# An attention loop rebuilt: four units in flight, transposes by DMA, PSUM banks of their own

## The chip, the cores and the metric

One Trainium2 chip, one core of it. The metric is the device time of one execution of the whole program in microseconds, given as the median of several runs. TensorE, VectorE, ScalarE and GpSimd compute; SyncE (SP) issues the DMAs.

## What is computed

64 images with 128 text tokens each go through a tokenizer, one attention block (A) and one transformer block, whose first half of the batch (L) and second half (S) differ in gains and in which heads and channels are kept. All of it is float32 at the interface.

```
h = tok(x, W)                                 # (64, 36, 192): patches @ W.T
h = concat([h, txt], axis=1)                  # (64, 164, 192)
h = h + attn(layernorm(h))                    # inner layernorm with gains, W_qkv, 12 heads of 16,
                                              # q and k layer-normed per head, softmax, W_proj
h = h + ffn(layernorm(h))                     # attention + MLP of 768, erf gelu; first 32 of the batch plain,
                                              # the others weighted sums over three widths (192, 96, 64)
```

## The kernel before, in words

**Units.** The batch is cut into 32 pairs of sequences. A unit is one pair in one attention block: units 0 to 31 are kind A (the first block, with the tokenizer and the per-head norm of q and k), 32 to 47 kind L and 48 to 63 kind S (the attention of the second block). After them an MLP stage takes the 32 pairs again (`run_mlp`, lines 272 to 286). A unit has three chunks of rows: the text tokens of each sequence (128 rows each) and the two images' tokens together (36 rows at partition 0 and 36 at 64). Products are made of float16 high and low parts of the activations and weights, so each `split_product` (1227) is five matmuls and a bias matmul. q and k of a head are laid out as 64 columns (`qs`, `ks`): high part, low part, high part again, and columns for the negated row maximum.

**Passage of a unit.** The input is loaded (`load_unit`, 353), normed on VectorE (`x_stats`, `x_norm`), split into high and low parts (`x_high` on ScalarE, `lows` on GpSimd), and transposed on TensorE (`x_transposes`, 1270, through `transposes_rows`, 1235) into the banks TP, from which ScalarE copies it to `xt` (`rows_copy`, 598). `qk_product` and `v_product` follow. In kind A q and k are normed per head: `qk_square`, `head_variance`, `head_power` (ScalarE, Ln and Exp), `head_norm` (VectorE, with three small steps and two passes over q and k), `gain` (GpSimd). They are split (`k_high`, `q_high`, `k_low`, `q_low`) and transposed on TensorE (`transposes_heads`, 1245; `heads_copy` and `heads_copy_1` on VectorE at 1012 to 1020) into `qT` and `kT`. Then come twelve score tiles of three heads each, queries as rows, into the two banks SM (`max_scores`, 1346), from each of which VectorE takes the row maxima (`maxes`, 1022). `shift` (1031) writes them, negated, into q's columns, q is transposed again (`shift` of TensorE, 1363, copied half by VectorE and half by ScalarE at 665), and the scores are made a second time with keys as rows into the two banks SE (`exp_scores`, 1355). ScalarE exponentiates them from there (`exps`, 670). PV (`pv_first`, `pv_image`, 1383 to 1402) goes into the banks SM, is copied to `oT` (`o_copy`), transposed (`o_transposes`, 1404, into SE's banks), divided (`o_norm`), split (`o_high`, `lows`), transposed (`ou_transposes`, 1414), copied to `ou`, projected (`proj`, 1424, into SE's banks) and added to the residual (`adds`, 1051), then stored.

**Order.** Nothing is scheduled at run time. `run_steps` (246) calls `step(n, ...)` of each engine for n = -2 to 64; each engine has its own `step` with an order written out by hand, and semaphores join them. In step n the maxima and the exponentials are those of unit n, the output part is of n-1, the products and norms of n+1 and the input of n+2. TensorE's `step` (1434) puts the parts of n-1 and n+1 between the score tiles of n. SM holds the maxima's scores and then PV; SE holds the exponentials' scores and then o and the projection. So `max_scores(n)` waits for `s_ot` of n-1, and `exp_scores(n)` for `s_y` of n-1 and for `s_qm` (the shifted q copied). SP's queue only loads and stores.

## Time and profile before

| | us |
|---|---|
| median of 3 runs | 2505.75 (2501.44 to 2534.77) |
| profiled execution, its own time | 2539.27 |
| its span, first to last instruction | 2537.5 |
| mean granted TensorE clock in it | 0.916 |

The profile is one execution, 1.3% above the median. Times in its views are microseconds from the start of the span. PE is TensorE's matmuls, PEld its weight loads, DVE VectorE, ACT ScalarE, POOL GpSimd, SPq the issue of DMAs on SP's queue. L and a number is the line of the kernel; in a row, `out<-in` are the tensors, `[x <-y]` is idle time ahead of the instruction and what ended it. 1.8 us of the execution lie outside the span.

### The profile page before, as it was taken

To read this page: it belongs to the slowest core of one execution; us is meant where nothing else is said; L and a number is where in the kernel's file an instruction comes from. 1 tells how busy PE (TensorE), PEld (TensorE's weight loads), DVE (VectorE), ACT (ScalarE), POOL (GpSimd) and SP (SyncE) were. 2 spreads that over 40 slices of the span, in tenths; PEclk is the share of its full clock that TensorE was granted. 3 is DMA by queue.
4 is the path that set the end of the run, shared out by engine and by line. 5 is a ranking of instruction groups with operands and counts; after the bars stand their busy time and mean duration, and the time that the engine had idled before them with its cause. 6 is when DMAs were issued, how large, how long until landed. Compare 5 with 4: busy or idle time off the path is not lost.

```text
span 2537.5 us, 70748 instructions
## 1 busy us (share of the span) xinstructions
PE 2192.8 (86%) x26960; PEld 1501.9 (59%) x26960; DVE 1789.6 (71%) x4023; ACT 1454.4 (57%) x2786; POOL 802.2 (32%) x828
## 2 busy tenths in 40 slices
PE   4498988888888888989999999999999858788888
PEld 3255555555555555556666666666666546667777
DVE  5767677767777777776676676676676446679998
ACT  0356666656666665666556556556556434457777
POOL 1222222222222222222222222222222145566775
PEclk9889898979889888899999999999999778999999
DMA  2000000000000000000000000000000012221110
GB/s 88 5 15 20 19 19 19 19 19 19 19 19 19 19 19 19 14 21 24 20 23 23 19 22 26 21 20 28 19 19 23 11 49 60 60 61 49 40 44 29
DMA packets 56574, 68.36 MB, mean 27 GB/s; under 512 B 6688, under 2 KB 43552, under 8 KB 56352
## 3 DMA queue, kind: packets, MB, share of 16 engines
q1 hardware_dynamic: 56480, 67.05, 8.3%
q8 instruction: 65, 1.06, 0.2%
q14 instruction: 29, 0.24, 0.0%
HBM read 40.09 MB, written 26.94 MB: 26 GB/s over the span
## 4 chain that ended last, share of the span: by engine, by line
PE 62%; issue 12%; ACT 10%; DVE 9%; POOL 5%; DMA 1%; ACTq 0%; DVEq 0%; SPq 0%; POOLq 0%
PE bank L1342 16%; PE bank L1232 14%; PE bank L1251 7%; PE bank L1380 5%; PE bank L1398 4%; PE bank L1254 4%; PE bank L1411 4%; ACT probs L678 3%; PE bank L1230 3%; PE bank L1552 2%; DVE negmax L1027 2%; DVE hvar L971 2%; POOL resb L544 2%; ACT sq L632 1%; POOL probs L555 1%
## 5 line engine op out<-in xcount | busy, mean ns | idle before, releaser
L1027 DVE TENSOR_REDUCE negmax<-bank 128x3 f32<-128x492 f32 (+1 forms) x768 | 480.4, 665 | 280.7 <-PE bank L1342 272.7
L678 ACT ACTIVATE probs<-bank 128x492 f32<-128x492 f32 (+1 forms) x768 | 411.0, 591 | 58.8 <-PE bank L1342 56.5
L1342 PE MATMUL bank<-kT,qT 64*128 64x164 f16 (+3 forms) x3072 | 279.3, 247 | 115.5 <-DVE negmax L1027 79.7
L1342 PE MATMUL bank<-qT,kT 64*128 64x164 f16 (+3 forms) x3072 | 307.0, 243 | 64.1 <-ACT probs L678 48.6
L1342 PEld LDWEIGHTS bank<-kT,qT 64*128 64x128 f16 (+3 forms) x3072 | 143.7, 100 | 266.3 <-DVE negmax L1027 139.8
L1342 PEld LDWEIGHTS bank<-qT,kT 64*128 64x128 f16 (+3 forms) x3072 | 157.1, 99 | 211.8 <-ACT probs L678 150.8
L1552 PE MATMUL bank<-w_fc,probs 128*128 128x192 f16 (+5 forms) x3456 | 233.0, 226 | 27.9 <-DVE outb L1150 13.5
L1552 PEld LDWEIGHTS bank<-w_fc,probs 128*128 128x128 f16 (+1 forms) x3456 | 217.2, 105 | 45.9 <-POOL probs L555 13.7
L770 ACT ACTIVATE gT<-bank,b_fc 128x328 f32<-128x328 f32 x384 | 184.5, 537 | 99.2 <-PE bank L1531 80.8
L489 POOL TENSOR_TENSOR os_<-on,os_ 128x192 f16<-128x192 f32 x64 | 35.1, 548 | 651.1 <-ACT os_ L698 651.1
L613 ACT ACTIVATE qk<-bank 128x384 f32<-128x384 f32 x192 | 94.4, 492 | 200.7 <-PE bank L1232 200.7
L689 ACT ACTIVATE oT<-bank 128x384 f32<-128x384 f32 x128 | 63.2, 494 | 219.1 <-PE bank L1398 219.1
L1015 DVE COPY qT<-bank 128x984 f16<-128x984 f16 x128 | 85.9, 671 | 134.7 <-PE bank L1254 133.3
L458 POOL TENSOR_TENSOR rstd<-ve,neghalf 128x6 f32<-128x6 f32 x64 | 92.9, 1452 | 256.7 <-DVE ve L932 256.7
L1380 PE MATMUL bank<-probs,v 128*32 128x164 f32 x3072 | 169.8, 325 | 0.0
L668 ACT ACTIVATE qT<-bank 128x984 f16<-128x984 f16 x64 | 63.4, 991 | 185.3 <-PE bank L1254 185.3
L1251 PE MATMUL bank<-idh,qs 128*128 128x128 f16 x1536 | 155.2, 248 | 4.1 <-DVE kT L1020 2.7
L1232 PE MATMUL bank<-w_qkv_A,xt 128*128 128x384 f16 (+1 forms) x960 | 156.3, 299 | 0.0
L1159 DVE TENSOR_TENSOR probs<-gT,probs 128x328 f16<-128x328 f32 x128 | 102.2, 798 | 66.4 <-ACT probs L780 64.6
L605 ACT ACTIVATE ou<-bank 128x768 f16<-128x768 f16 (+1 forms) x128 | 76.3, 648 | 106.6 <-PE bank L1241 106.6
L555 POOL TENSOR_TENSOR probs<-gT,probs 128x328 f16<-128x328 f32 x128 | 116.0, 913 | 47.2 <-ACT probs L780 47.1
L1251 PEld LDWEIGHTS bank<-idh,qs 128*128 128x128 f16 x1536 | 112.1, 113 | 21.6 <-issue 4.6
(220 smaller groups left out, 4548.4 us busy)
## 6 DMA issues: line engine op xcount, KB each, us to landing
h_scratch<-outb SPq DMA_DIRECT2D x32, 288.0 KB, 2.1
hin<-h_scratch SPq DMA_DIRECT2D x32, 288.0 KB, 2.8
x_scratch<-outb SPq DMA_DIRECT2D x32, 288.0 KB, 2.1
hin<-in_txt SPq DMA_DIRECT2D x32, 192.0 KB, 2.4
x2in<-x_scratch SPq DMA_DIRECT2D x32, 192.0 KB
h1in<-h_scratch SPq DMA_DIRECT2D x32, 192.0 KB
out<-outb SPq DMA_DIRECT2D x32, 192.0 KB
patches<-in_patches SPq DMA_DIRECT2D x32, 100.0 KB, 2.2
```

Of the source, the lines that this page charges most:

```text
L555: nc.gpsimd.tensor_tensor(gL[b][:, 1, :], gF[i % 2][:, 1, :], gH[b][:, 1, :], ALU.subtract).then_inc(m_lp, 1)
L678: nc.scalar.activation(probs[0:rows, c, heads_of(g), :], SE[t % 2][0:rows, 0:HG * SEQ].rearrange("p (h s) -> p h s", h=HG), ACT.Exp).then_ ...
L770: nc.scalar.activation(gF[i % 2][:, j, :], bank[j][:, 0:TOK], ACT.Gelu, bias=b_fc1[:, row, t:t + 1], scale=1.0 / WS).then_inc(m_g, 1)
L1027: V.tensor_reduce(out=negmax[0:rows, c, heads_of(g)], in_=SM[t % 2][0:rows, 0:HG * SEQ].rearrange("p (h s) -> p h s", h=HG), op=ALU.max, a ...
L1159: V.tensor_tensor(gL[b][:, 0, :], gF[i % 2][:, 0, :], gH[b][:, 0, :], ALU.subtract).then_inc(m_ld, 1)
L1232: last = mm(out, lhs[:, t, :], w[:, slot, cols], start=i == 0 and bias is None, stop=i == 4)
L1251: tr(half(TP[b])[:, t * SEQ:t * SEQ + TXT], src[:, H * b + 2 * t:H * b + 2 * t + 2, :].rearrange("p a k -> p (a k)"), idh[:, :])
L1254: last = tr(half(TP[b])[:, t * SEQ + TXT:(t + 1) * SEQ], src[r:r + IMG, 2 * H + 2 * t:2 * H + 2 * t + 2, :] .rearrange("p a k -> p (a k)") ...
L1342: last = mm(bank_of[t % 2][q:q + m, cols], lhs[r:r + BLK, h // 2, o:o + m], rhs[r:r + BLK, h // 2, SEQ * b:SEQ * (b + 1)], start=True, sto ...
L1380: mm(SM[b][q:q + 32, g * SEQ:(g + 1) * SEQ], v1[u][:, b, h, :], probs[:, b, h, :], start=g == 0, stop=False, tile_position=(0, q), skip_gr ...
L1398: last = mm(SM[b][q:q + 32, g * SEQ:(g + 1) * SEQ], v1[u][r:r + IMG, 2, h, :], probs[r:r + IMG, 2, h, :], start=False, stop=g == 2, tile_p ...
L1552: last = mm(yacc[c][0:r, 0:ch], g[b][:, j, c * P:c * P + r], w[:, slot, t, :], start=i == 0 and j == 0 and g is gH and slot == 0, stop=i = ...
```

## The change

The attention loop is rebuilt; setup and the MLP stage keep their program but for the tensors they lie in.

- **Steps.** In step n the output part and the last PV are of unit n-1, the exponentials of n, the **maxima of n+1**, and the input, the norm and the qk product of n+2. `negmax`, `qs`, `mv`, `ve` and `rstd` are now two each.
- **Transposes.** Those of x, o, q, k and shifted q leave TensorE, and the copies out of PSUM leave VectorE and ScalarE. SP issues them as DMA transposes from SBUF to SBUF: one DMA for rows (`turn_rows`, 9 blocks of 128 x 128), three for heads (`turn_heads`: 12 blocks of 128 x 128, and twice 6 of 48 x 128, as the 36 image rows are padded to 48). Only `o_transposes` (float32) stays on TensorE.
- **Banks.** SM holds the maxima's scores (and the projection), SE only the exponentials', TP holds PV, o and the tokens; G0 and G1 the qkv products. Each bank of SM and SE has a semaphore pair of its own, and tiles are partly taken out of order.
- **ScalarE** loads one table set ahead of the loop that has Ln, Exp, Copy and Square; Ln takes the scale and epsilon itself.
- **GpSimd** takes over the add of `shifts` and, for L and S, the normed residual (`residual_norm`) from VectorE.
- `prepare_fc2()` runs before the first step rather than inside step -1, and TensorE waits for the whole setup before the first step.

SP, and TensorE's order, after the change:

```diff
+            def turn_rows(src, dst, s_done):
+                sp.dma_start_transpose(dst[:, :, :, :].rearrange("p c t n -> p (c t) n"),
+                                       src[:, :, :].rearrange("p c n -> p (c n)")).then_inc(s_done, 16)
+            def turn_heads(src, dst, s_done):
+                sp.dma_start_transpose(dst[:, :, :, 0:TXT].rearrange("p b t n -> p (b t) n"),
+                                       src[:, 0:2 * H, :].rearrange("p g k -> p (g k)")).then_inc(s_done, 16)
+                for b in range(2):
+                    r = IMG_AT[b]
+                    sp.dma_start_transpose(dst[:, b, :, TXT:RUN],
+                                           src[r:r + IMG_PAD, 2 * H:3 * H, :].rearrange("p g k -> p (g k)"))\
+                        .then_inc(s_done, 16)
...
+            def turn_shifted_q(n):
+                released(s_ml, at(n, 1, 1))
+                turn_heads(qs[par(n)], qT[par(n)], s_qs[par(n)])
...
+            def step(n, K):          # SP
+                if K[2]:
+                    load_unit(plus(n, 2), K[2])
+                if K[0]:
+                    turn_shifted_q(plus(n, 0))
+                if K[1]:
+                    turn_q(plus(n, 1))
+                if K[-1]:
+                    turn_o(plus(n, -1))
+                if K[1]:
+                    turn_k(plus(n, 1))
+                if K[2]:
+                    turn_x(plus(n, 2))
+                if K[-1]:
+                    store_unit(plus(n, -1), K[-1])
...
+            def step(n, K):          # TensorE
+                if K[-1]:
+                    pv_images(plus(n, -1))
+                    o_transposes(plus(n, -1), 0)
+                    o_transposes(plus(n, -1), 1)
+                    o_transposes(plus(n, -1), 2)
+                if K[2]:
+                    tok(plus(n, 2), K[2])
+                if K[1]:
+                    v_product(plus(n, 1), K[1], (0, 1))
+                    v_product(plus(n, 1), K[1], (2,))
+                if K[0]:
+                    exp_scores(plus(n, 0), (0, 1, 2, 3))
+                    exp_scores(plus(n, 0), (5,))
+                    exp_scores(plus(n, 0), (4,))
+                    pv_text(plus(n, 0), 0, None)
+                    exp_scores(plus(n, 0), (7,))
+                    exp_scores(plus(n, 0), (6,))
+                if K[-1]:
+                    proj(plus(n, -1), K[-1], K[0], K[1], (0, 1))
+                    proj(plus(n, -1), K[-1], K[0], K[1], (2,))
+                if K[0]:
+                    exp_scores(plus(n, 0), (9,))
+                    exp_scores(plus(n, 0), (8,))
+                if K[1]:
+                    max_scores(plus(n, 1), (0, 1))
+                if K[0]:
+                    pv_text(plus(n, 0), 1, K[2])
...
```

Behind that TensorE's order is: `max_scores` tile 2, `exp_scores` tile 10, `max_scores` 3, qk product of chunk 0 of unit n+2, `max_scores` 4 and 5, chunk 1, `max_scores` 6 and 7, chunk 2, `max_scores` 8 and 9, `exp_scores` 11, `max_scores` 10 and 11. `turn_q`, `turn_k`, `turn_o` and `turn_x` wait on SP for the low part of their source, and for the readers of their destination, before they issue. VectorE's order:

```diff
+            def step(n, K):          # VectorE
+                if K[1]:
+                    q_low(plus(n, 1))
+                if K[-1]:
+                    o_norm(plus(n, -1), 2)
+                if K[2]:
+                    x_stats(plus(n, 2), K[2])
+                if K[1]:
+                    k_low(plus(n, 1))
+                if K[2]:
+                    x_norm(plus(n, 2))
+                if K[-1]:
+                    adds(plus(n, -1), (0,))
+                    adds(plus(n, -1), (1,))
+                    adds(plus(n, -1), (2,))
+                if K[1]:
+                    maxes(plus(n, 1), (0, 1, 2, 3, 4, 5, 6, 7, 8, 9))
+                if K[2]:
+                    head_sums(plus(n, 2), K[2])
+                if K[1]:
+                    maxes(plus(n, 1), (10,))
+                if K[2]:
+                    head_variance(plus(n, 2), K[2])
+                    head_refine(plus(n, 2), K[2])
+                    head_norm(plus(n, 2), K[2])
+                if K[1]:
+                    maxes(plus(n, 1), (11,))
+                    shift(plus(n, 1))
+                if K[0]:
+                    o_norm(plus(n, 0), 0)
+                    o_norm(plus(n, 0), 1)
```

ScalarE's order in a step: exponential 10 of n-1, Ln and Exp of the head variance of n+1, exponential 11 and the copies of o of n-1, the high parts of q, the tokens, k (n+1) and o (n-1), exponentials 0 and 1 of n, v of n+1, exponentials 3, 2, 5, 4, the high part of x, v's last chunk, exponentials 6, 7, 8, the copies of two chunks of qk of n+2, exponential 9, the third chunk, the square. GpSimd's: low part of o, rstd and low part of x, the residual of n+1, then gain, `head_shift` and `clear_shift` of n+2.

## Rows read from the trace of the kernel before

**Rows 1.** The page's first part: busy time of each engine, with its share.
```profile
PE 2192.8 (86%) x26960; PEld 1501.9 (59%) x26960; DVE 1789.6 (71%) x4023; ACT 1454.4 (57%) x2786; POOL 802.2 (32%) x828
```

**Rows 2.** Windows: stretch, length, busy time of each engine, clock, DMA share, GB/s.
```profile
155.00:1150.00 995.00, 885.10 (x10563) 576.67 (x10563) 718.55 (x1502) 617.69 (x1097) 264.75 (x245) 0.88 0.06 19
1150.00:2060.00 910.00, 824.99 (x10980) 539.91 (x10978) 595.38 (x1439) 507.61 (x959) 204.43 (x227) 0.93 0.07 22
...
699.90:731.10 31.20, 28.09 (x329) 18.21 (x333) 23.55 (x49) 19.05 (x32) 8.50 (x8) 0.86 0.06 19
```

**Rows 3.** The chain of waits: start, length, what; one product in neighbouring units.
```profile
808.41 2.52 PE bank L1232 x15
839.70 2.44 PE bank L1232 x15
...
1818.87 2.51 PE bank L1232 x15
1873.07 2.58 PE bank L1232 x15
```

**Rows 4.** The timeline of one A unit: start, length, engine, line, operation.
```profile
699.91 0.39 PE L1342 MATMUL bank<-kT,qT 64*128 64x164 f16 x6 [0.63 <-ACT oT L690]
...
701.00 0.34 PE L1230 MATMUL bank<-b_row_A,both_rows 128*128 128x384 f16 x1
...
701.17 0.98 PE L1232 MATMUL bank<-w_qkv_A,xt 128*128 128x384 f16 x5
...
706.77 1.10 PE L1342 MATMUL bank<-kT,qT 64*100 64x164 f16 x12
...
707.22 2.62 POOL L483 TENSOR_TENSOR qk<-qk,gains 128x1152 f32<-128x1152 f32 x1 [0.49 <-ACT sq L632]
...
708.56 1.32 DVE L974 TENSOR_SCALAR hvar<-hvar 128x72 f32<-128x72 f32 x1
...
712.71 0.32 DVE L1037 TENSOR_TENSOR qs<-negmax,qs 128x36 f16<-128x36 f32 x1
...
713.43 0.85 PE L1251 MATMUL bank<-idh,qs 128*128 128x128 f16 x6
...
714.21 0.36 PE L1254 MATMUL bank<-idh,qs 36*128 36x36 f16 x6
...
715.65 0.99 ACT L668 ACTIVATE qT<-bank 128x984 f16<-128x984 f16 x1 [2.96 <-PE bank L1254]
...
730.61 1.35 PE L1398 MATMUL bank<-probs,v 36*32 36x164 f32 x24
```

**Rows 5.** Groups by line, 512 to 1011 us: busy, mean ns of one, idle before.
```profile
L678 ACT ACTIVATE probs<-bank 128x492 f32<-128x492 f32 (+1 forms) x180 | 97.1, 595 | 14.0 <-PE bank L1342 13.8
...
L662 ACT ACTIVATE qs<-qk 128x1152 f16<-128x1152 f32 x15 | 18.1, 1206 | 0.0
...
L632 ACT ACTIVATE sq<-qk 128x1152 f32<-128x1152 f32 x15 | 17.5, 1164 | 0.5
...
L1027 DVE TENSOR_REDUCE negmax<-bank 100x3 f32<-100x492 f32 (+1 forms) x181 | 113.2, 664 | 74.1 <-PE bank L1342 72.4
...
L971 DVE TENSOR_REDUCE hvar<-sq 128x72 f32<-128x1152 f32 x15 | 20.3, 1353 | 2.3 <-ACT sq L632 2.3
...
L1015 DVE COPY qT<-bank 128x984 f16<-128x984 f16 x30 | 20.1, 671 | 32.9 <-PE bank L1254 32.9
...
L489 POOL TENSOR_TENSOR os_<-on,os_ 128x192 f16<-128x192 f32 x15 | 8.2, 548 | 164.4 <-ACT os_ L698 164.4
```

**Rows 6.** DMA: the queue in the page, an issue with its landing, an issue's length.
```profile
q1 hardware_dynamic: 56480, 67.05, 8.3%
...
h_scratch<-outb SPq DMA_DIRECT2D x32, 288.0 KB, 2.1
...
714.22 0.36 SPq L374 DMA_DIRECT2D h_scratch<-outb  x1
```

**Rows 7.** Groups by line, VectorE, 60 to 100 us: preparing fc2's weights.
```profile
L918 DVE TENSOR_TENSOR w_fc<-gT,w_fc 128x1152 f16<-128x1152 f32 (+2 forms) x4 | 4.6, 1155 | 0.1
```

More of the change, by code:

```diff
@@ L244, in kind, with kinds_at @@
             return "A" if n < PAIRS else "L" if n < PAIRS + LARGE else "S"
+        def kinds_at(n):
+            return {i: kind(n + i) for i in range(-BEHIND, AHEAD + 1)}
         def run_steps(eng, step):
-            n = -2
-            while n <= UNITS:
-                kinds = [kind(n + i) for i in (-1, 0, 1, 2)]
+            n = -AHEAD
+            while n < UNITS + BEHIND:
+                K = kinds_at(n)
                 end = n
-                while [kind(end + i) for i in (-1, 0, 1, 2)] == kinds:
+                while end < UNITS + BEHIND and kinds_at(end) == K:
                     end += 1
                 pairs = (end - n) // 2
-                if n < 2 or n % 2 or pairs < 2:
-                    step(n, n % 2, *kinds)
+                if n < BEHIND + 2 or n % 2 or pairs < 2:
+                    step(n, K)
                     n += 1
```

783 lines of the change are left out of this document (354 added, 429 removed).

## The prediction

> **What bounds the kernel now.** The page comes first [rows 1]: TensorE is busy 86% of the span, VectorE 71%, ScalarE 57%, GpSimd 32%. No engine is full, so the bound is either TensorE or a chain that hands work round. The stretches [rows 2] divide the span: 155 us of setup, 995 us for the first 32 units (kind A), 910 us for the next 32 (kinds L and S), 477 us of MLP. The change leaves the MLP's program as it is, so everything has to come out of the 1905 us between 155 and 2060. The chain of waits gives the period of a unit, by the same product one unit on: 808.41 to 839.70 is 31.3 us, and 1818.87 to 1873.07 is two units, 27.1 us each [rows 3]. I use 31.2 (995 over some 31.9 units) and 27.1.
>
> The timeline of one A unit [rows 4] shows how one period is made. At 699.91 the score tiles for the maxima begin, two banks and VectorE's reductions in turn. VectorE finishes the shift (negated maxima into q) at 713.03. TensorE transposes the shifted q, ScalarE copies it out until 716.64, and the tiles for the exponentials begin right behind. The last PV product ends near 731.9, with o still to be copied out (the same step ends at 699.7 in the unit before) before SM is free and the next maxima can begin. So a unit is a serial round: 13.1 us of maxima, 3.7 us for the shifted q, 14.3 us of exponentials and PV. TensorE works in 28.1 of the 31.2 us [rows 2] only because the next unit's products and transposes fill the gaps.
>
> **What goes from the engines.** TensorE: in this A unit the transposes of shifted q take 0.85 + 0.36 for one half and as much for the other, 2.4 us [rows 4], those of q as much, those of k 1.6 and the two of rows 0.68 each: 7.7 us of 28.1, leaving 20.4. In a whole L/S unit (825 us busy over some 33.5 units [rows 2], 24.6) about 6.3 go and 18.3 stay. VectorE: 22.5 us per A unit (718.6 over 31.9) loses five copies of 0.67 and the add of shifts, 1.36 [rows 5]: 17.8. ScalarE: 19.3 loses two table loads of 1.28, the copy of q, 0.99, and the copies of xt and ou, 1.23 and 1.19: 13.4. GpSimd: 8.3 gains one pass over qk of 2.6 [rows 4]: 10.9. (Small durations without a row here are means of the same view as rows 5.) So none of these engines can bound a unit at 31.2 any more. TensorE's 20.4 is the floor, were all waits hidden; its share of the span is a bound that I don't expect to be reached. The table loads lay beside the reductions (709.56 to 712.42), so their removal alone is worth 0. The new padding of q and k (48 rows for 36) costs only bytes.
>
> **What takes the place.** Every transpose is now one or three entries on SP's queue, in this order in a step: shifted q of n, q of n+1, o of n-1, k of n+1, x of n+2. SP's queue is in order, so each waits behind the one ahead of it, also when its own data are ready. The maxima of n+1 need k of n+1, and shifted q of n+1 needs these maxima. This closes a round: shift(n), four turns on SP, maxima of n+1, shift(n+1). I work it out in two parts.
>
> Part 1, from shift to the landing of k. The trace has no DMA transpose; this is the unknown. Nearest rows [rows 6]: a plain 288 KB transfer lands 2.1 us after its issue (2.8 for a load), and an issue holds SP's queue for 0.36 us. A turn of heads reads 24 x 64 x 128 values and twice 48 x 768, 2 bytes each, 540 KB: 2.1 x 540/288 = 3.9 us. A turn of rows reads 128 x 1152 x 2 = 288 KB: 2.1 us. Taken one after the other: 3.9 + 3.9 + 2.1 + 3.9 = 13.8 us. The sources are ready in time: q after the gain, the norm and the new pass on GpSimd (2.6 us), its high part 1.2 [rows 5] and low part 0.76, some 3.3 to 4 us after the shift; o about 7 us after it (two more copies on ScalarE and GpSimd's 0.55 + 0.91 [rows 5]); k_low about 6. Bounds: below, only the ten issues, 10 x 0.36 = 3.6 us, with the landing of 2.1: then part 1 ends with o_low at 7 us and 2 x 0.36 + 2.1 after it, 10 us. Above, every block of 128 columns as an issue of its own: 24 per turn of heads, 9 per turn of rows, (3 x 24 + 9) x 0.36 + 2.1 = 31 us. I take 13.8, the plain rate, since the same engines move the bytes.
>
> The Trainium skill speaks to both sides, in sentences the sum doesn't use. "Advanced Engine Details and Errata", section X-Bar Transpose (TRN2), says that such transposes run as fast as other DMAs, some 90% of a copy's rate; by it part 1 would be about as I have it. "DMA: Bandwidth & Descriptors", section Why a DMA increments its semaphore by 16 and not by 1, gives for generations before the newest one push command per tile on the issuing sequencer, 8,192 tiles in 262,144 cycles, and 631 cycles for a small instruction from HBM; at the sequencer's 1.2 GHz (the first page's section Clock Domains) an estimate is 132 tiles x 27 ns + 3 x 0.5 = 5.1 us per turn of heads and 2.5 per turn of rows, so 17.8 us and the landing on top, near 19. No run shown here has either.
>
> Part 2, from the landing of k to the next shift. TensorE issues, in order: eight text tiles at 0.2 us each (six matmuls take 0.39 [rows 4]), PV of 0.8, an exponential's image tile of 0.55 (twelve matmuls take 1.10 [rows 4]) and three qk products of 1.15 (0.34 of bias overlapping 0.98 [rows 4]): 1.6 + 0.8 + 0.55 + 3.45 = 6.4 us to the end of the third product. The reductions (0.665 each [rows 5]) follow within this. In an A unit then: copy of qk 0.49 and square 1.16 to 8.1; head sums 1.35 [rows 5], behind the tenth maximum, to 9.6; GpSimd's gain of 2.6 runs from 8.1 to 10.8, and the small variance operation ends with it, as it does now (708.56 + 1.32 = 709.88 beside a gain that ends at 709.84 [rows 4]), 11.0; refinement of 0.56+0.25+0.23 to 12.0, norm 1.36 to 13.4, last maximum 0.67 and shift 0.25+0.32 to 14.6; with hops 14.8. In an L or S unit the head chain is absent: image tiles of maxima at 0.55 and of the last exponential give 8.6 at tile 10, then two reductions and the shift, 10.6.
>
> The lane beside part 1 must fit under it: after the shift, TensorE finishes PV and o of the unit before, tok and v products by about 5.3 us, then ten exponential tiles paced by ScalarE (eight of 0.55 to 0.59 [rows 5], v copies 0.5+0.39, high part of x 0.68) with the projection: 7.4 us in A, 6.7 in L/S. That is 12.7 and 12.4, one us under 13.8. So the cover is thin, and a faster queue gains only that one us.
>
> **The sum.** A: 13.8 + 14.8 = 28.6 for 31.2, 2.6 less. L/S: 13.8 + 10.6 = 24.4 for 27.1, 2.7 less. 32 x 2.6 + 32 x 2.7 = 170 us. Against it, preparing fc2's weights is now ahead of the first unit's statistics instead of beside it: about 10 us once: 4.6 for four subtractions [rows 7], 2.7 for the conversions and 2.6 for the scalings. 2539.3 - 160 = 2379 for the profiled execution, which lies 1.3% above the median of the runs, 2505.75; scaled by it, 2348. I forecast 2350 us. What is late next is the queue: SP's last wait before the maxima.
>
> **The rivals.**
> 1. The queue costs more than a plain copy (slower side). Place: SP's queue, between shift and maxima. Both kinds break even when part 1 is 16.4 us, 1.19 times my price; that is the point from which it decides. At 1.4 times, 19.4 us, A is 34.2 and L/S 30.0: +3.0 and +2.9, with the 10 some 200 us, 2739, scaled 2700. For it: no row shows a transposing transfer, four turns stand in one in-order queue ahead of the maxima, and the mean packet now is 1.2 KB (67.05 MB in 56,480 [rows 6]) while a row of one transposed block is 128 values, 256 bytes. Against it: the queue's transfers take 8.3% of the DMA engines' time [rows 6], and a step's transposes carry 3 x 540 + 2 x 288 = 2.2 MB, under four times the 0.6 MB that a unit loads and stores now. The page on DMA gives this side too (its estimate of 19 stands above). 22%.
> 2. The queue is far slower, an issue per block: 31 us, A 45.8, L/S 41.6, about +940, 3430 scaled. 10%.
> 3. The transposes hide wholly: part 1 ends at the lane's 12.7 and 12.4; 27.5 and 23.0, (3.7 + 4.1) x 32 = 250, less the 10: 2299, scaled 2270. For it: engines idle, o may be ready sooner. 18%.
> 4. The queue takes 15.6 to 17.2 us: no difference. 13%.
> The forecast itself, 2300 to 2440: 37%.
>
> **Chances and range.** About 2% either way is what a measurement of this kernel can tell. Faster is the forecast and rival 3, 0.55; same 0.13; slower, rivals 1 and 2, 0.32. The range is 2210 (part 1 at its lower bound and hops hidden) to 2760 (rival 1), leaving out rival 2 and a little of the ends. The likeliest case's own range is 2270 to 2440.
>
> **What would show it.** Right: no copies from PSUM to qT, kT, xt; SP's transposes landing about 4 and 2 us after issue; VectorE's first maximum waiting on a DMA; periods near 28.6 and 24.4; TensorE's share about 80% of a unit by fewer matmuls. Wrong: a turn of heads over 5 us from issue to landing, TensorE idle some 5 us before the maxima (rival 1), or no wait at all on kT (rival 3). Part 2 is wrong if shift comes later than 15 us after kT lands in an A unit.

## The result, and the profile after

| | before | after |
|---|---|---|
| median of the runs | 2517.82 us (4 runs, 2501.44 to 2534.77) | 2743.54 us (4 runs, 2741.06 to 2747.14) |
| profiled execution, span | 2537.5 us | 2742.6 us |
| granted clock, mean of the span | 0.916 | 0.728 |

The ratio is 1.0897, 95% interval 1.0807 to 1.0987: 9% slower. The forecast was 2350 us, so its direction is wrong. The time lies in the range given and 1.6% above that of rival 1 (2700).

The page after, its busy shares and the granted clock in 40 slices, to be held against [rows 1]:

```profile
PE 2240.1 (82%) x21200; PEld 1440.2 (53%) x21200; DVE 1568.1 (57%) x3575; ACT 1186.8 (43%) x2402; POOL 983.1 (36%) x954
...
PEclk9866666666666666666766666777666658989999
...
q1 hardware_dynamic: 631968, 208.70, 37.2%
...
PE 39%; SPq 22%; DVE 15%; issue 9%; DMA 8%; POOL 5%; ACT 2%; DVEq 0%; POOLq 0%; ACTq 0%
...
h_scratch<-outb SPq DMA_DIRECT2D x32, 288.0 KB, 2.3
...
qT<-qs SPq DMA_TRANSPOSE x384, 2.9
```

TensorE has a fifth fewer instructions (21200 for 26960) and is still busy longer. The clock row says why: sixes and sevens through the attention loop, nines in the MLP behind it. SP's queue holds 22% of the chain. The queue moves eleven times the packets of [rows 6] and three times the bytes.

The windows, in the columns of [rows 2]; the last stretch is one unit of kind L:

```profile
155.00:1150.00 995.00, 826.62 (x7119) 501.15 (x7120) 562.09 (x1201) 414.57 (x807) 316.75 (x250) 0.65 0.40 78
1150.00:2060.00 910.00, 790.04 (x7411) 471.94 (x7410) 455.74 (x1094) 381.96 (x740) 277.26 (x292) 0.69 0.48 92
1703.80:1734.90 31.10, 26.90 (x259) 15.89 (x251) 15.07 (x38) 12.96 (x25) 9.30 (x10) 0.67 0.47 91
```

The clock is 0.65 and 0.69 where [rows 2] have 0.88 and 0.93. What this does to one product is seen with the shapes kept apart (1300 to 1900 us; TensorE's product of 128x384 in kind L; first the kernel before, then the one after; columns as in [rows 5]):

```profile
L1232 PE MATMUL bank<-w_qkv_L,xt 128*128 128x384 f16 x135 | 26.4, 326 | 0.0
```

```profile
L1307 PE MATMUL bank<-w_qkv_L,xt 128*128 128x384 f16 x200 | 58.5, 444 | 0.0
```

SP's queue in an A unit after, from the shift (it ended at 819.37) to the turn of x:

```profile
819.47 1.44 SPq L397 DMA_TRANSPOSE qT<-qs  x1
820.96 2.83 SPq L401 DMA_TRANSPOSE qT<-qs  x2
824.21 1.42 SPq L397 DMA_TRANSPOSE qT<-qs  x1
825.67 2.85 SPq L401 DMA_TRANSPOSE qT<-qs  x2
828.79 1.24 SPq L393 DMA_TRANSPOSE ou<-os_  x1
830.32 1.44 SPq L397 DMA_TRANSPOSE kT<-ks  x1
831.90 2.77 SPq L401 DMA_TRANSPOSE kT<-ks  x2
834.91 1.29 SPq L393 DMA_TRANSPOSE xt<-xa  x1
836.41 0.41 SPq L389 DMA_DIRECT2D h_scratch<-outb  x1
```

A transposing entry holds the queue for 1.24 to 1.56 us, a plain one 0.41 (0.36 in [rows 6]). Over the whole run the median is 1.43 us for a text entry of q (128 rows of 1536 values), 1.52 for its image entries (48 rows of 768), 1.28 for o's; single ones take up to 2.56. From the first entry to the end of k's last there are 15.2 us. In the chain of a unit of kind L the end of the queue is seen together with what it releases:

```profile
1704.32 0.34 DVE qs L1120
...
1712.47 1.25 SPq L401
...
1713.91 4.35 DMA ou<-os_
...
1718.30 2.58 PE bank L1307 x15
1720.88 2.17 PE bank L1359 x18
```

The shift ends at 1704.66, o's transpose is issued 9.3 us later and takes 4.35 to land, the projection takes 2.58, two score tiles follow, and the maxima begin. The wait for k doesn't end the chain here, it ends beside it: k's last entry left the queue at 1720.59.

The loop by parts. Both parts are read off the VectorE timeline as the prediction has them: part 1 from the end of a shift to the first maximum of the next unit, part 2 from there to the end of the next shift. Each figure is a mean over 15 to 21 units in 500 to 1080 us (A) and 1300 to 1900 us (L and S).

| us | A: part 1 + part 2 | L/S: part 1 + part 2 |
|---|---|---|
| before | 19.75 + 13.30 = 33.05 | 16.88 + 10.41 = 27.29 |
| forecast | 13.8 + 14.8 = 28.6 | 13.8 + 10.6 = 24.4 |
| after | 17.26 + 18.55 = 35.81 | 17.91 + 12.67 = 30.58 |

The difference closes: 32 x 2.76 + 32 x 3.29 = 194 us, and the first qkv product of the setup starts at 97.39 us for 87.45, 10 more; together 204 for the 205 between the spans. So nearly all of the loss is in the loop, and each of the four parts after is over its forecast.

### The profile page after: what moved, and what is told of

Read it like the earlier page. It is cut to its first block, busy times and chain, and to the rows that moved or that the text cites. A ratio compares the mean times of both kernels' runs of the same rounds, so it can differ in the third digit from the quotient of the medians.

```text
span 2742.6 us, 59935 instructions
## 1 busy us (share of the span) xinstructions
PE 2240.1 (82%) x21200; PEld 1440.2 (53%) x21200; DVE 1568.1 (57%) x3575; ACT 1186.8 (43%) x2402; POOL 983.1 (36%) x954
## 3 DMA queue, kind: packets, MB, share of 16 engines
q1 hardware_dynamic: 631968, 208.70, 37.2%
## 4 chain that ended last, share of the span: by engine, by line
PE 39%; SPq 22%; DVE 15%; issue 9%; DMA 8%; POOL 5%; ACT 2%; DVEq 0%; POOLq 0%; ACTq 0%
PE bank L1359 15%; PE bank L1307 14%; SPq L401 14%; SPq L397 7%; DMA ou<-os_ 6%; DVE negmax L1108 4%; PE bank L1390 3%; DVE qs L1118 3%; PE bank L1305 3%; PE bank L1556 2%; POOL resb L653 2%; DVE qk L1086 2%; POOL probs L664 1%; PE bank L1535 1%; DMA kT<-ks 1%
## 5 line engine op out<-in xcount | busy, mean ns | idle before, releaser
L1359 PE MATMUL bank<-qT,kT 64*128 64x164 f16 (+3 forms) x3072 | 378.1, 294 | 121.5 <-ACT probs L786 86.1
L1390 PE MATMUL bank<-probs,v 128*32 128x164 f32 x3072 | 229.9, 443 | 56.7 <-ACT probs L786 56.7
L1144 DVE SCALAR_TENSOR_TENSOR outb<-bank,resb 128x192 f32<-128x192 f32 x192 | 62.3, 354 | 354.9 <-PE bank L1307 353.8
L1556 PEld LDWEIGHTS bank<-w_fc,probs 128*128 128x128 f16 (+1 forms) x3456 | 216.0, 104 | 47.3 <-DVE outb L1225 16.2
L1307 PE MATMUL bank<-w_qkv_A,xt 128*128 128x384 f16 (+1 forms) x960 | 219.4, 385 | 0.0
L1431 PE MATMUL bank<-idf,oT 128*128 128x128 f32 x576 | 150.5, 417 | 72.9 <-ACT oT L797 50.6
L573 POOL TENSOR_TENSOR qk<-qk,gains 128x1152 f32<-128x1152 f32 x32 | 83.8, 2619 | 350.9 <-ACT sq L733 350.9
L1390 PEld LDWEIGHTS bank<-probs,v 128*32 128x32 f32 x3072 | 109.9, 148 | 121.1 <-issue 81.1
L1431 PEld LDWEIGHTS bank<-idf,oT 128*128 128x128 f32 x576 | 95.6, 203 | 131.1 <-ACT oT L797 84.7
L1307 PEld LDWEIGHTS bank<-w_qkv_A,xt 128*128 128x128 f16 x960 | 126.8, 133 | 55.1 <-issue 39.3
L550 POOL TENSOR_SCALAR resb<-hin,mv,rstd 128x192 f32<-128x192 f32 x96 | 95.7, 1008 | 123.9 <-DVE outb L1144 86.1
```

The lines of the kernel that those rows point to most:

```text
L550: nc.gpsimd.tensor_scalar(resb[u][:, c, :], hin[u][:, c, :], mv[u][:, c, 0:1], rstd[u][:, 1, c:c + 1], ALU.subtract, ALU.mult).then_inc(s_ ...
L1307: last = mm(out, lhs[:, t, :], w[:, slot, cols], start=i == 0 and bias is None, stop=i == 4)
L1359: last = mm(bank_of[t % 2][q:q + m, cols], lhs[r:r + BLK, o:o + m], rhs[r:r + BLK, b, h // 2, 0:SEQ], start=True, stop=True)
L1390: last = mm(TP[b][q:q + 32, g * SEQ:(g + 1) * SEQ], v1[u][:, b, h, :], probs[:, b, h, :], start=g == 0, stop=False, tile_position=(0, q), ...
L1431: last = tr(O_BANK[c][:, g * P:(g + 1) * P], oT[:, g, c, :], idf[:, :])
L1556: last = mm(yacc[c][0:r, 0:ch], g[b][:, j, c * P:c * P + r], w[:, slot, t, :], start=i == 0 and j == 0 and g is gH and slot == 0, stop=i = ...
```

## The experiments

Fourteen kernels, each timed in turn with the kernel before, whose median moved between 2518 and 2541 us. So ratios are compared across runs; a difference of some 20 us between two medians can be that movement alone. "Clock" is the mean of the span; parts as in the table above. Edits are on the kernel after unless said.

| run | median, us | ratio to before (95%) | clock | A: parts 1 + 2 | L/S: parts 1 + 2 |
|---|---|---|---|---|---|
| after | 2743.54 | 1.0897 (1.0807 to 1.0987) | 0.728 | 17.26 + 18.55 | 17.91 + 12.67 |
| e1_text_turns_only | 2393.94 | 0.9476 (0.9420 to 0.9533) | 0.841 | 14.34 + 15.81 | 14.42 + 10.40 |
| e2_half_blocks | 2525.26 | 1.0002 (0.9968 to 1.0036) | 0.804 | 15.63 + 16.43 | 16.11 + 10.65 |
| e3_clock_fill | 2630.08 | 1.0406 (1.0343 to 1.0469) | 0.844 | 17.03 + 17.11 | 17.41 + 10.97 |
| e4_shift_on_vector | 2716.45 | 1.0768 (1.0700 to 1.0837) | 0.746 | 17.14 + 17.33 | 17.79 + 12.74 |
| e5_shifted_q_on_tensor | 2606.41 | 1.0328 (1.0223 to 1.0434) | 0.812 | 15.94 + 17.76 | 17.55 + 11.23 |
| e6_shifted_q_and_o_on_tensor | 2489.83 | 0.9881 (0.9778 to 0.9983) | 0.855 | 15.00 + 15.75 | 17.01 + 10.13 |
| e7_with_add_on_vector | 2479.75 | 0.9838 (0.9738 to 0.9938) | 0.859 | 15.26 + 15.41 | 16.63 + 10.23 |
| e8_early_q_and_k | 2488.09 | 0.9792 (0.9756 to 0.9827) | 0.850 | 15.26 + 15.40 | 17.21 + 10.10 |
| e9_small_image_blocks | 2713.28 | 1.0681 (1.0634 to 1.0728) | 0.755 | 17.03 + 17.11 | 17.71 + 13.19 |
| e10_text_in_two_entries | 2890.75 | 1.1424 (1.1362 to 1.1485) | 0.713 | 19.64 + 18.43 | 19.99 + 12.65 |
| e11_entries_with_few_bytes | 2492.49 | 0.9815 (0.9743 to 0.9887) | 0.812 | 15.09 + 16.26 | 15.77 + 10.88 |
| e12_scores_ahead_of_projection | 2679.96 | 1.0671 (1.0565 to 1.0778) | 0.758 | 17.72 + 16.41 | 17.95 + 12.02 |
| e13_ahead_with_clock_fill | 2638.17 | 1.0445 (1.0382 to 1.0507) | 0.836 | 17.41 + 16.73 | 17.51 + 10.93 |
| e14_ahead_with_q_and_o_on_tensor | 2741.37 | 1.0860 (1.0796 to 1.0925) | 0.788 | 18.60 + 18.95 | 18.17 + 10.83 |

**Fewer entries: e1_text_turns_only.** The two image entries of every turn of heads are left out, so attention's image columns are computed on zeros.

```diff
-                for b in range(2):
-                    r = IMG_AT[b]
-                    sp.dma_start_transpose(dst[:, b, :, TXT:RUN], ...).then_inc(s_done, 16)
```

> Leaves out the two transposing DMAs of the image rows in every turn of heads (q, k and shifted q), so their columns stay zero: six of the nine entries that stand on SP's queue for heads go, while the bytes fall only from 2.2 to 1.8 MB a step. Queue theory (each transposing entry holds the queue for some 1.25 to 1.45 us whatever its size): 6 x 1.4 = 8.4 us less queue per unit; TensorE's and ScalarE's lane then bounds part 1 at some 13 us for 16.6 to 17.8, so 3 to 4 us less per unit, 2480 to 2550 us. Byte theory (the DMA engines' rate on 256-byte pieces bounds): 20% fewer bytes, 2 us less per unit, 2600 to 2640. Clock theory (TensorE's lower granted clock is what costs, the queue only stands beside it): within 40 us of the changed kernel's 2743.

350 us fall away, more than any of the three theories had, and the kernel is 5% faster than before. Part 1 falls by 2.9 and 3.5 us, part 2 by 2.7 and 2.3, with the clock up from 0.73 to 0.84. Six of the eleven transposing entries of a step are gone, but also their bytes.

**Fewer bytes in the same entries: e2_half_blocks, e9_small_image_blocks, e11_entries_with_few_bytes.** e2 turns only the first sequence's six text blocks, e9 one image block of six in each image entry, e11 one block in every entry of a turn of heads. What isn't turned stays zero.

```diff
 # e9 (e2: dst[:, 0, :, 0:TXT] <- src[:, 0:H, :]; e11: e9 and dst[:, 0, 0:1, 0:TXT] <- src[:, 0:2, :])
-                    sp.dma_start_transpose(dst[:, b, :, TXT:RUN], src[r:r + IMG_PAD, 2 * H:3 * H, :]...)
+                    sp.dma_start_transpose(dst[:, b, 0:1, TXT:RUN], src[r:r + IMG_PAD, 2 * H:2 * H + 2, :]...)
```

> Leaves out half of the text blocks in every turn of heads (sequence 1's text columns of q, k and shifted q stay zero): the same number of entries on SP's queue, but 540 KB become 343 KB a turn. Queue theory: the large entry still takes 1.4 us, so within 25 us of 2743. Byte theory: 27% fewer transposed bytes, and a landing of the o turn nearer to 3 than to 4.4 us: 2600 to 2680. Clock theory: no change.

> The changed kernel with the two image DMAs of every turn cut from six blocks to one (five sixths of the image columns of q, k and shifted q stay zero): all eleven transposing entries stand, and 0.37 MB of 2.2 MB go. Beside it, the kernel without these entries went from 2743 to 2394 and the one with half the text bytes to 2525. If the entry's hold on the queue (1.25 us with 18 blocks of 16 rows) doesn't depend on its size and is what the missing entries gave: at most 60 us less than 2743, 2680 to 2740. If it was their bytes: 2480 to 2560.

> The kernel after, with every entry of a turn of heads kept but each cut to its first block (the text transfer one block of 12, each image transfer one of 6; the rest of q and k stays zero, so attention is computed on other numbers with the same instructions). The turns of rows are whole. The queue is left with the entries' own price. Theory (entries are what part 1 pays): each entry still holds the queue 1.2 to 1.45 us, part 1 stays at 15.5 to 16 us as with half of the text blocks, and the time is near that run's, 2480 to 2540. Rival (bytes are what it pays): part 1 falls to 14.4 us, where it was with no image entries, or lower, the time to 2400 or less.

SP's queue in e9 and in e11:

```profile
1511.36 1.30 SPq L397 DMA_TRANSPOSE qT<-qs  x1
1512.70 2.96 SPq L401 DMA_TRANSPOSE qT<-qs  x2
```

```profile
1316.65 1.14 SPq L397 DMA_TRANSPOSE qT<-qs  x1
1317.84 2.48 SPq L401 DMA_TRANSPOSE qT<-qs  x2
```

An image entry cut to a sixth still holds the queue 1.4 us, and a text entry cut to a twelfth 1.14 for 1.44. By the medians the images' bytes are worth 30 us (55 by the ratios), half of the text's 218, nearly all of both 251. e9 and e11 came out as expected of entries; e2, at 2525 us, lies below all three of its expectations: the entries stood, and still 218 us went.

The reason is seen in the time that the queue takes, from the first entry of shifted q to the end of k's last (means of the same stretches, A and L/S):

| us | after | e9 | e2 | e11 | e10 (below) |
|---|---|---|---|---|---|
| queue | 15.1, 15.5 | 15.0, 15.3 | 13.7, 13.9 | 13.2, 13.6 | 17.7, 17.9 |
| part 1 | 17.26, 17.91 | 17.03, 17.71 | 15.63, 16.11 | 15.09, 15.77 | 19.64, 19.99 |

In all five, part 1 is the queue's time and 1.9 to 2.5 us more. The text's bytes act through the hold: the median of a text entry of q is 1.43 us in after, 1.22 in e2, 1.12 in e11, and that of the image entries behind it goes from 1.52 to 1.25 and 1.22 although e2 leaves these as they are. They don't act through o's landing, whose median is 2.9 us in after, e2 and e11 alike. With next to no bytes in the turns of heads, and 18.3% of the DMA engines' time for 37.2%, the queue still takes 13.2 and 13.6 us: that is the price of the entries. TensorE's own work ends not far ahead of it in e11, where TensorE waits for o, k and q only 0.5 (A) and 0.7 us (L/S) a unit.

**More entries, the same bytes: e10_text_in_two_entries.**

```diff
-                sp.dma_start_transpose(dst[:, :, :, 0:TXT]..., src[:, 0:2 * H, :]...)
+                for b in range(2):
+                    sp.dma_start_transpose(dst[:, b, :, 0:TXT], src[:, b * H:(b + 1) * H, :]...)
```

> The kernel after, with the large text transfer of each turn of heads issued as two entries of half the size (12 groups of the 24 each); bytes, order and everything else as they are, waits raised from 48 to 64. In the profile of after an entry held SP's queue about 1.4 us whatever it moved. Theory (the queue pays by the entry): three more entries per step, a turn of heads now holds the queue some 5.7 us instead of 4.4, part 1 grows by 3 to 4 us in both kinds, 64 units make 180 to 260 us: 2930 to 3000. Rival (the queue pays by the bytes, an entry being held only by the ones ahead of it that the engines haven't taken yet): each half holds about 0.7 us, the time stays within 30 us of 2744.

```profile
1319.57 2.54 SPq L398 DMA_TRANSPOSE qT<-qs  x2
1322.15 2.55 SPq L403 DMA_TRANSPOSE qT<-qs  x2
```

Each half is held 1.27 us, as long as an image entry, so a turn of heads goes from some 4.3 to 5.1 us. Three of them make 2.4; part 1 grew by 2.38 and 2.08, part 2 not at all, the time by 147 us. TensorE's waits for o, k and q grow from 1.0 to 3.4 us a unit in A and from 1.9 to 3.6 in L/S. The theory's 180 to 260 was too much since four entries hold 1.27 each and not 1.4, but the rival (bytes, no change within 30 us) is out. So in the kernel after a longer queue makes part 1 longer by as much, and the queue pays first of all by the entry.

**The clock: e3_clock_fill.** Twelve matmuls of 512 columns per step, into banks that are free, their results unused.

```diff
+                    fill(K, 3, SE[0])        # behind pv_images; 2 behind o's second transpose; 2 behind v
+                    fill(K, 1, SM[1])        # behind exponentials 1 and 3; 3 ahead of the projection
```

> The changed kernel with twelve matmuls of 512 columns more per step on TensorE (into score banks that are free, and never read): after the PV images, between the o transposes, after v, between the exponential tiles and before the projection; 12 x 0.21 = 2.5 us of work at the higher clock. Clock theory: the mean granted clock in the attention loop rises from 0.67 to 0.85 or more, the qk products go back from 2.3 to 1.15 us, and 2 to 3 us per unit go: 2560 to 2640 in spite of the added work. Queue theory: part 1 stays at 16.6 to 17.8, the clock may rise, gain in part 2 at most 1 to 2 us: 2640 to 2700. If the fill is only load: 2760 to 2850.

The clock rises to 0.80 and 0.85 in the loop, and part 2 falls from 18.55 to 17.11 and from 12.67 to 10.97 us, the latter 0.4 above the forecast, though TensorE has twelve more products to do. The product of 384 columns in kind L, 444 ns in after, is at 359 in the same stretch:

```profile
L1307 PE MATMUL bank<-w_qkv_L,xt 128*128 128x384 f16 x180 | 40.1, 359 | 0.0
```

Part 1 hardly moves (0.2 and 0.5), and the queue takes what it took (15.3 and 15.4 us). So the clock is a cause of part 2's excess, and of part 1's only those 0.2 and 0.5. It is worth at least the 113 us measured, since the fill itself costs something.

**The cast behind GpSimd: e4_shift_on_vector.** The add of shifts goes back from GpSimd to VectorE, behind the norm.

```diff
-                    head_shift(plus(n, 2), K[2])         # GpSimd
+                V.tensor_tensor(qk[:, :, :, :], qk[:, :, :, :], shifts..., ALU.add).then_inc(s_qkb, 1)
```

> The add of the shifts to q and k goes back from GpSimd to VectorE (A units only). In the changed kernel the first operation of the shift (the cast of the maxima) takes 2.12 us for 0.25, ending as GpSimd's pass ends. Theory that this wait counts: 1.87 us go, 1.36 us of add come ahead of the last maximum, and q is ready earlier: 0.5 to 1.5 us per A unit less, 2695 to 2730. Rival (the queue has slack for it, or the add on VectorE costs as much): 2735 to 2780.

The negated maxima's cast, groups by line, after (512 to 1011 us) and e4 (500 to 1080 us):

```profile
L1118 DVE CAST qs<-negmax 128x36 f16<-128x36 f32 x14 | 29.9, 2132 | 1.4
```

```profile
L1121 DVE CAST qs<-negmax 128x36 f16<-128x36 f32 x17 | 4.3, 255 | 1.8
```

In after, the cast of 36 columns ends with GpSimd's pass over qk (816.30 + 2.62 = 818.92; the cast 816.90 + 2.12 = 819.02). In e4 it takes 0.255, part 2 of A falls by 1.2 us, L and S not at all. The time falls by 27 us, which alone would say little, since the intervals of the two ratios overlap.

**Transposes back on TensorE: e5, e6, e7, e8.** e5 turns the shifted q on TensorE again (two banks of SE, copies by VectorE and ScalarE), e6 also o (banks of SM, copied by VectorE), e7 is e6 with e4's add, e8 is e7 with the high parts of q and k made early in L and S, and their low parts moved too, but still behind the shift in VectorE's order.

```diff
-                if K[0]:
-                    turn_shifted_q(plus(n, 0))           # SP
+                    shift(plus(n, 0))                    # TensorE: 24 transposes with the identity
-                    turn_o(plus(n, -1))                  # SP (e6)
+                    ou_transposes(plus(n, -1), K[0], K[1])   # TensorE (e6)
```

> The changed kernel with one part undone: the transposes of the shifted q go back to TensorE (into the exponentials' two banks, which are free then) and their copies to VectorE and ScalarE, as before the change. Three entries and 540 KB leave SP's queue, which is the head of it. Entries and bytes cost together (what the two kernels with less to transpose showed: 2.9 to 3.5 and 1.6 to 1.8 us of part 1): part 1, 17.3 in A and 17.9 in L/S, falls to 13 to 14; TensorE's granted clock rises above 0.75 and part 2 falls by 1 to 2 us: 2400 to 2520 us. If only the clock mattered, the copies would be added and part 1 stay above 16.5: 2620 to 2700.

> As the kernel before it, and the transposes of o go back to TensorE too (into the maxima's banks ahead of the projection), their copies to VectorE, which is idle there. The projection no longer waits for a landing (2 to 4.4 us after its issue in the changed kernel), and k moves up by 1.5 us in the queue. If the queue still bounds: 1 to 2 us per unit less, 2320 to 2440. If the lane of TensorE and ScalarE bounds by then: within 25 us of the kernel with the shifted q alone.

> The kernel with shifted q and o on TensorE, and the add of the shifts on VectorE rather than GpSimd as well. In the changed kernel alone this edit gave 27 us. If it is the cast waiting for GpSimd's pass, the same 0.5 to 1.5 us per A unit again: 15 to 50 us less than the kernel without it. Rival: with a shorter queue q's readiness matters more (2.6 against 1.36 us), 50 to 80 us less.

> The kernel with shifted q and o on TensorE and the add on VectorE, and for L and S units the high and low parts of q and k made beside the last exponentials of the unit before rather than after the shift (in A units q's low part only comes ahead of the copy of the shifted q). The order on SP is the same. If part 1 (16.6 us in L/S, 15.3 in A) is now the time from q's and k's readiness through their two turns, q can be issued some 4 us earlier in L/S: part 1 falls to 12.5 to 14 there, 80 to 130 us less than 2480: 2350 to 2400. If TensorE's and ScalarE's lane bounds part 1: within 25 us of 2480.

TensorE gets its work back, and the time falls: by 137 us for shifted q, by 117 more for o. Both gave less than expected (e5 2606 for at most 2520, its part 1 15.9 and 17.6 for 13 to 14; e6 2490 for at most 2440); the cause stays open. e6 and e7 come out 1 to 2% under the kernel before, with intervals up to 0.998 and 0.994: not slower, and perhaps not 2% faster. In e7 an A unit takes 30.7 us, part 2 in L and S is back at 10.2, and the clock in the loop is 0.82 and 0.87. The add on VectorE gives e7 only 10 us over e6 and 0.34 us of A's part 2, less than e4 had led me to expect. e8 missed: q's entry still went out behind the shift (1524.89 behind 1524.2), since q's low part ran between the two (0.76 us from 1524.03). Against e7 it shows no difference that these runs can tell.

**The order on TensorE: e12, e13, e14.** Score tiles 9 and 8 of the exponentials are put ahead of the projection that waits for o; e13 adds e3's fill; e14 is this order in e7.

```diff
-                if K[-1]:
-                    proj(plus(n, -1), K[-1], K[0], K[1], (0, 1))
-                    proj(plus(n, -1), K[-1], K[0], K[1], (2,))
                 if K[0]:
                     exp_scores(plus(n, 0), (9,))
                     exp_scores(plus(n, 0), (8,))
+                if K[-1]:
+                    proj(...)                             # the two calls, here
```

> The kernel after, with TensorE's score tiles 9 and 8 of the exponentials moved ahead of the projection that waits for o's transpose (they need nothing of it); the queue is untouched. In the chain of after, part 1 of both kinds ends with: entry of o to its landing (2.8 to 4.35 us), projection 2.6, these two tiles 1.7, first maximum. The last entry of k is issued 4.4 to 5.4 us behind that of o, and k lands about when the two tiles end. Theory (two ends of the queue lie side by side, o with the projection and k): the maxima then wait for k itself, TensorE shows DMA kT waits in most units, part 1 falls by 0.3 to 1 us, the time by 20 to 60 us. Rival (the program order of TensorE is what part 1 pays, k has long landed): part 1 falls by 1.5 us and the time by 90 to 110 us, to about 2640.

TensorE in e12, a unit of kind L whose shift ended at 1520.2:

```profile
1526.85 0.39 PE L1359 MATMUL bank<-qT,kT 64*128 64x164 f16 x6
...
1533.88 1.71 PE L1359 MATMUL bank<-qT,kT 64*100 64x164 f16 x12 [1.19 <-ACT probs L786]
1535.52 2.58 PE L1307 MATMUL bank<-w_prj_L,ou 128*128 128x192 f16 x15
1538.03 1.18 PE L1359 MATMUL bank<-kT,qT 64*128 64x164 f16 x6
```

The wait for o is gone (7.5 us in 2 cases over the whole kernel, 66.7 in 62 in after), and the time falls by 64 us. But it falls in part 2 (by 2.1 us in A and 0.65 in L/S); part 1 stays at 17.7 and 18.0 us: neither expectation. It isn't k that ends it, since TensorE comes to the maxima without a gap. It is TensorE's own lane, with its waits for ScalarE's exponentials (51.1 us in 1300 to 1900 us, 26.5 in after): from 1520.2 it takes until 1538.0, 17.8 us, where the forecast gave this lane 12.4.

> Both edits on the kernel after: score tiles 9 and 8 ahead of the projection, and the twelve filling matmuls that hold TensorE's clock up (0.80 and 0.85 with them alone). With the tiles alone the wait on o's transpose was gone, part 1 stayed at 17.7 and 18.0 us, and TensorE worked without a gap from its score tiles to the maxima, at the lower clock. Theory (two lanes of about one length stand beside part 1: TensorE's own at the lower clock, and the queue with k's landing): with the clock up TensorE's lane is short and the queue's end is left, so part 1 stays near 17 us as with the fill alone, TensorE waits for kT in most units, and the time is within 30 us of 2630. Rival (only TensorE's lane and its order count): part 1 falls below 16 us and the time to 2540 or less.

As the theory had it: part 1 is 17.4 and 17.5, the time 2638, 8 us from e3's, and TensorE waits for kT 31 times, 46.1 us, in 500 to 1900 us. With clock and order both mended the end of the queue is left. So two lanes of about one length stood beside part 1 of the kernel after: the queue's (17.4 in e13) and TensorE's at the lower clock (17.8 in e12). The first was made by the entries. Whether the second was made by the first, through the clock, is not shown: in e12, without the wait for o, TensorE waits about as much longer for ScalarE, and the clock is 0.70 and 0.71, for 0.64 and 0.70 in after.

> The variant with shifted q and o turned on TensorE and the add of shifts on VectorE (ratio 0.984 to before) with score tiles 9 and 8 ahead of the projection. There TensorE waits little for o (its own transposes and a copy), and the clock is 0.86. Theory: the order is worth at most what is left of these waits, under 0.5 us in a unit; 2450 to 2480, ratio 0.97 to 0.985. Rival (program order pays as it did on the kernel after, 1 us in a unit): 2410 to 2430, ratio near 0.955.

Both expectations are wrong: 2741 us, 10% over e7. TensorE waited for ScalarE's exponentials ahead of tiles 9 and 8, a gap in which e7 does the projection:

```profile
1505.68 1.10 PE L1388 MATMUL bank<-qT,kT 64*100 64x164 f16 x12 [1.57 <-ACT probs L777]
1506.71 2.05 PE L1320 MATMUL bank<-w_prj_L,ou 128*128 128x192 f16 x15
1508.75 1.12 PE L1388 MATMUL bank<-kT,qT 64*128 64x164 f16 x6
```

The clock in A's stretch is 0.68 for e7's 0.82, part 1 is 3.3 us longer there and part 2 3.5. Which share the gap has and which the clock wasn't tried, nor why the clock is lower.

## Why the prediction was wrong

**The step that failed** is the price of part 1, "Taken one after the other: 3.9 + 3.9 + 2.1 + 3.9 = 13.8 us", with its reason, "I take 13.8, the plain rate, since the same engines move the bytes". The place named there is right: four turns, ten entries, in one in-order queue between shift and maxima. The price is off by 3.5 us (A) and 4.1 (L/S). The sum counts four landings, each as long as its bytes. The queue is held per entry instead (e10: three more entries, 2.1 to 2.4 us; e11: next to no bytes in the turns of heads, part 1 still 15.1 to 15.8), and the text's bytes add some 1.4 to 1.9 us by longer holds (e2, e11). That the ten holds add up to 14.0 us in A and 14.6 in L/S, near the 13.8, is luck. What the sum lacks stands beside them: 1.1 and 0.9 us of gaps between entries, and 2.2 and 2.4 outside the queue's time, nearly all of it behind the end of k's last entry, for its landing and the first score tile. So 14.0 + 1.1 + 2.2 = 17.3 and 14.6 + 0.9 + 2.4 = 17.9. The floor "only the ten issues, 10 x 0.36" used a plain issue's 0.36 where a transposing one holds 1.24 to 1.56: ten of these are some 14 us before the last one lands. The upper bound, an issue for every block, doesn't happen.

**The second failed step** is part 2, whose terms were taken at the clock of the kernel before. Of the 429 us by which the loop is over its forecast, part 1 has 32 x (3.46 + 4.11) = 242 and part 2 32 x (3.75 + 2.07) = 186. Neither makes the kernel 9% slower by itself. With part 1 as measured and part 2 as forecast, the units would take 32.06 and 28.51 us for the 33.05 and 27.29 of the kernel before: with the 10 us of the setup some 17 us longer, less than 1%. With part 1 as forecast and part 2 as measured they would take 32.35 and 26.47: some 39 us shorter.

On the two pages of the Trainium skill: the rule of one push per tile in "DMA: Bandwidth & Descriptors" of the Trainium skill (section Why a DMA increments its semaphore by 16 and not by 1) gave near 19 us, closer than my 13.8. But its mechanism is not what e9 shows, where an entry of 3 tiles by the prediction's count holds the queue as long as one of 18, nor what e11 shows, where 88 tiles fewer in the text entry take 0.31 us off its hold. The figure of about 90% of a copy's rate in "Advanced Engine Details and Errata", section X-Bar Transpose (TRN2), isn't borne out in this kernel: the queue's share of the DMA engines rose by (0.372 x 2742.6 - 0.083 x 2537.5) x 16 = 12,950 us for 142 MB, 11 GB/s per engine, against 67.05 MB in 0.083 x 2537.5 x 16 = 3370 us, 20 GB/s, before. That is 55% of the rate, as a mean over all packets; the packets of before are 1.2 KB in the mean and the added ones 246 bytes, and no run has plain transfers of that size.

**The lane beside part 1** was given 12.7 and 12.4 us (its terms for L/S, 5.3 + 6.7, give 12.0). With the queue relieved (9.5 and 9.8 us) and the clock up, e1's part 1 is 14.3 and 14.4; at the lower clock e12's is 17.8. In e12 score tiles start 6.6 us after the shift instead of 5.3, and from there to the end of the projection it takes 11.2 instead of 6.7 to 7.4. In the chain of after above, the same steps take 5.7 and 12.2 with the two last tiles, of which the wait for o is 2.0. So rival 3 (hidden wholly, 2270) was not reached even with a queue as short as e1's, and the remark that "a faster queue gains only that one us" had the right thought with a wrong number.

**Part 2** was 14.8 and 10.6. In L and S the working is right, at the clock of the trace that it was read from: 10.40 in e1, 10.65 in e2, 10.1 to 10.2 in e6 to e8. In after it is 12.67, since the clock is 0.69 and a product of 384 columns takes 444 ns for 326. The prediction took durations from [rows 4, 5] and didn't ask at what clock the new schedule would run them. What the clock does around the wait for o, in the unit of the chain above:

```profile
1710.00:1712.00 2.00, 1.26 (x15) 0.63 (x13) 1.73 (x5) 1.27 (x3) 2.00 (x3) 1.00 0.79 146
1712.00:1714.00 2.00, 1.33 (x13) 0.62 (x15) 0.96 (x3) 1.74 (x5) 0.96 (x1) 0.74 0.67 104
...
1713.50:1718.00 4.50, 2.78 (x33) 1.39 (x31) 0.46 (x2) 2.91 (x6) 1.41 (x2) 0.50 0.75 117
1718.00:1725.00 7.00, 6.70 (x55) 4.39 (x57) 2.36 (x6) 0.58 (x1) 3.44 (x4) 0.50 0.64 142
1725.00:1735.00 10.00, 10.00 (x84) 4.80 (x87) 6.06 (x10) 2.99 (x6) 1.22 (x2) 0.75 0.09 29
```

TensorE falls to 0.50, its level of 1.2 GHz, before the wait for o, which lasts from 1716.3 to 1718.3. Ahead of the fall it stood in short waits for ScalarE between score tiles, busy 1.26 and 1.33 of 2 us. It stays at 0.50 through the wait and through the projection, score tiles and two products, and is back at 2.4 GHz only at 1730, within the unbroken row of work behind the wait. That idle time and clock go together is shown: e1, e2 and e11 relieve the queue and the mean clock rises from 0.73 to between 0.80 and 0.84; e3 fills idle time and it rises to 0.84. That the waits for the queue are what lowered it is not shown: in e12, without the wait for o, the clock is 0.70 and 0.71 (0.64 and 0.70 in after), with longer waits for ScalarE in its place. The transposes that left TensorE's order may have filled such gaps before; no run tells the two apart. In A, the cast that ends with GpSimd's pass takes 1.9 us more than the working's "shift 0.25+0.32"; with the add back on VectorE part 2 of A is 1.2 us shorter at the lower clock (e4), and 0.34 at the higher (e7 beside e6). So e1's 15.81 would be 14.6 to 15.5 without it, an estimate, beside the 14.8 forecast; up to 0.7 us of A's part 2 stays unexplained.

**The rest.** The copies, transposes and table loads went from the engines about as worked out (in 500 to 1080 us VectorE is busy 324.83 us, 20.1 in each of 16.2 A units, and 18.2 without the held part of the cast, for the 17.8 worked out; ScalarE 243.43, 15.0 for 13.4), and neither bounded it. Preparing fc2 ahead of the first unit costs 10 us, as forecast; its four subtractions take 4.0 for the 4.6 of [rows 7]. The period before, 31.2 for A, was too short for the stretch measured above (33.05), which by itself would have made the change look better, not worse. TensorE's forecast share of "about 80% of a unit" doesn't follow from its own terms (20.4 of 28.6 us is 71%, 18.3 of 24.4 is 75%). The forecast for the span misses by 364 us: 32 x (35.81 - 28.6) = 231 for A, 32 x (30.58 - 24.4) = 198 for L/S, less the 65 for the shorter periods of before that it was set against.

**The signs.** Of those named for being wrong, two came: a turn of heads takes over 5 us (some 6: the first one above is issued at 819.47, its last entry at 822.55, and an entry of q lands 2.9 us after its issue in the median), and in A the shift comes more than 15 us after k lands. TensorE isn't idle for 5 us before the maxima, as rival 1 had it, but 0.8 and 1.4 us a unit for o, and in A it never waits for kT in 500 to 1080 us: at the lower clock its own work came to the maxima as late as k.

**The rivals.** Rival 1, "the queue costs more than a plain copy", is the case, with its place (SP's queue between shift and maxima) and its side; its point of 16.4 us was passed. (Against the period of 33.05 that A has in the stretch measured, part 1 alone would have had to reach 18.25 us there; in L/S 16.7.) Its price of 19.4 us was 1.5 to 2 us high for part 1, and its time of 2700 comes out near only because the lower clock in part 2, which no case of mine had, filled the difference. It had 22%. The fact that should have weighed more stood in the text: 256 bytes a row against a mean packet of 1.2 KB, and four turns in one queue.

Of part 1's excess of 3.5 and 4.1 us the queue alone would leave 3.2 and 3.6 (e3, clock up: 17.03 and 17.41). TensorE's lane at the lower clock alone would leave about as much (e12: 17.7 and 18.0). What is left open: what lowered the clock in the new schedule, the waits for the queue or the order on TensorE with less work in it, and what the order does to the clock in e14.

## What to carry to other kernels

An operation that the trace doesn't show isn't priced by its bytes at the rate of another kind: if it stands in an in-order queue between one unit's result and the next one's start, count its entries and give each a holding time, and let the forecast rest on the breakeven per entry (here 16.4 - 13.8 = 2.6 us over ten entries: 0.26 us above the price of each). Count the end too: what lies between the last entry and the work that waits for it (here over 2 us). A rebuilt schedule can run TensorE at a lower clock, as here with a fifth fewer instructions: durations read at 0.9 are not safe for it. Of a bundle of moves take the ones that leave the round: with k, q and x turned by DMA and shifted q and o on TensorE the ratio to before is 0.984 to 0.988, with all five by DMA 1.09.

## What the hardware showed unexpectedly

- A transposing DMA between two on-chip buffers holds SP's queue for 1.12 us (median) with 8 of the tiles counted in the prediction and 1.43 with 96 (e11, after), single ones up to 2.56; a plain one 0.36 to 0.41 in the rows shown.
- A small VectorE cast (128x36) took 2.13 us beside a pass of GpSimd, ending with it, and 0.255 without (after, e4). The last reduction, which overlaps the same pass at its start, kept its 0.66.
- Twelve idle-time matmuls per step made the kernel 113 us faster, with the clock up (0.64 to 0.80 and 0.70 to 0.85 in the two stretches).
- Moving a product of 2 us across two score tiles on TensorE gained 64 us in one schedule and lost 262 in another (e12, e14).
